# Expert stage in eight pipeline steps with another split of its operations over the engines, and gate logits in column groups

**Profiler page.** How to read it: one execution, slowest core, us unless ns; L and a number is a source line. 1 busy time by engine, 2 the same in 40 slices (tenths; PEclk the granted TensorE clock), 3 DMA queues, 4 the chain that set the end, 5 groups by cost and what they waited for, 6 DMA issues and landing times. The chain is left out here.

```text
span 3626.8 us, 66711 instructions
## 1 busy us (share of the span) xinstructions
PE 2865.1 (79%) x18746; PEld 2253.5 (62%) x18761; DVE 2729.3 (75%) x6281; ACT 1743.7 (48%) x3675; POOL 1456.9 (40%) x1690
## 2 busy tenths in 40 slices
PE   0213555999999824999799969999799999948887
PEld 0211223777776813888699958888566666636665
DVE  7386775888887094444388869999699999959997
ACT  6544674666665202444333312222355555548886
POOL 5105664555553201344266636666222222113322
PEclk9998666999999556999899979999899999979999
DMA  3131112112221303333321110000100000000000
GB/s 96 39 106 67 46 49 61 35 34 33 33 33 14 99 0 104 99 98 98 87 58 58 59 34 20 20 20 20 46 24 23 23 23 23 8 24 24 20 23 27
DMA packets 141547, 164.30 MB, mean 45 GB/s; under 512 B 41616, under 2 KB 124432, under 8 KB 141200
## 3 DMA queue, kind: packets, MB, share of 16 engines
q1 hardware_dynamic: 120336, 105.50, 9.4%
q0 software_dynamic: 21120, 57.70, 6.7%
HBM read 113.86 MB, written 49.28 MB: 45 GB/s over the span
## 5 line engine op out<-in xcount | busy, mean ns | idle before, releaser
L1654 ACT ACTIVATE xattn_probs<-xattn_shifted 128x308 f32<-128x308 f32 x512 | 235.6, 460 | 332.2 <-DVE xattn_shifted L1717 331.4
L1560 PE MATMUL xattn_ps_s<-xattn_k_diag,xattn_q_t 128*128 128x308 f32 x1024 | 350.1, 424 | 0.0
L1567 PE MATMUL xattn_ps_p<-identity,xattn_probs 128*77 128x128 f32 x2048 | 311.9, 275 | 21.0 <-ACT xattn_probs L1654 20.9
L1660 ACT COPY xattn_p_t<-xattn_ps_p 77x512 f32<-77x512 f32 x512 | 290.4, 567 | 20.0 <-PE xattn_ps_p L1567 19.6
L1567 PEld LDWEIGHTS xattn_ps_p<-identity,xattn_probs 128*77 128x77 f32 x2048 | 243.6, 148 | 60.3 <-ACT xattn_probs L1654 43.0
L1479 POOL TENSOR_TENSOR xattn_k_diag<-xattn_k_t,same_head 128x616 f32<-128x616 f32 x128 | 160.7, 1279 | 153.2 <-ACT xattn_k_t L1638 152.5
L2026 PE MATMUL chosen_ps_h<-chosen_w,chosen_x_t 128*128 x816 | 210.4, 406 | 2.2 <-DVE chosen_x_t L2108 1.8
L2220 PE MATMUL shared_ps<-shared_x_t,shared_w 128*128 128x256 f32 x1536 | 196.5, 285 | 1.4 <-DVE shared_x_t L2290 1.4
L2220 PEld LDWEIGHTS shared_ps<-shared_x_t,shared_w 128*128 128x128 f32 x1536 | 190.5, 193 | 1.8 <-DVE shared_x_t L2290 1.8
L2026 PEld LDWEIGHTS chosen_ps_h<-chosen_w,chosen_x_t 128*128 128x128 f32 x816 | 149.2, 189 | 44.5 <-issue 9.6
L1715 DVE TENSOR_REDUCE xattn_top<-xattn_ps_s 128x4 f32<-128x308 f32 x256 | 121.3, 474 | 58.8 <-PE xattn_ps_s L1560 56.3
(11 more groups left out here) (425 smaller groups left out, 8269.7 us busy)
## 6 DMA issues: line engine op xcount, KB each, us to landing
chosen_rows<-chosen_o SPq DMA_DIRECT2D x68, 256.0 KB, 2.2
x_resident<-in_x SPq DMA_DIRECT2D x32, 256.0 KB, 2.7
route_raw<-in_L_attn_gp_w SPq DMA_DIRECT2D x8, 1024.0 KB, 4.9
x_rows<-gates_x_in SPq DMA_DIRECT2D x32, 256.0 KB, 2.1
attention_rows<-linear_out SPq DMA_DIRECT2D x32, 256.0 KB, 2.1
xattn_rows<-attention_rows SPq DMA_DIRECT2D x32, 256.0 KB, 2.7
out<-conv_x_out SPq DMA_DIRECT2D x32, 256.0 KB, 2.1
expert_rows<-experts_o SPq DMA_DIRECT2D x24, 256.0 KB, 2.1
```

Of the source, the lines that this page charges most:

```text
L1560: nc.tensor.matmul(ps_s[g % 2][:, 0:GROUP * SC], q_t[:, p, c, h * P:(h + 1) * P], k_diag[:, p, c, first:first + GROUP, :], start=True, sto ...
L1567: last = nc.tensor.transpose(ps_p[g % 2][0:SC, j * P:(j + 1) * P], probs[:, g % 2, j, :], k.identity[:, :])
L1654: nc.scalar.activation(probs[:, g % 2, :, :], shifted[:, g % 2, :, :], ACT.Exp).then_inc(s_p, 1)
L1660: nc.scalar.copy(p_t[0:SC, gg % 2, :, h * P:(h + 1) * P], ps_p[g % 2][0:SC, :].rearrange("p (n q) -> p n q", n=GROUP)).then_inc(s_pt, 1)
```

**Timings so far.**

| What | Value |
| --- | --- |
| time, median of 3 | 3626.21 us |
| profiled execution, its own time and its span | 3628.55 us, 3626.8 us |
| busy over the span: PE, DVE, ACT, POOL | 79%, 75%, 48%, 40% |
| slices 5 and 6 of 40 (363 to 544 us, within `experts`), busy tenths: PE, DVE, ACT, POOL | 5 5, 7 7, 6 7, 6 6 |
| the same slices, granted TensorE clock | 6 6 tenths |
| slice 14 (1179 to 1269 us, `ffn_logits`): PE busy, granted clock, DMA | 8 tenths, 5 tenths, 99 GB/s at 3 tenths busy |

**Reference program.**

```python
def rmsnorm(x, w, eps):
    return x * jax.lax.rsqrt(jnp.mean(jnp.square(x), axis=-1, keepdims=True) + eps) * w
def act_quant(x):
    scale = 127.0 / jnp.maximum(jnp.max(jnp.abs(x), axis=-1, keepdims=True), 1e-05)
    return jnp.clip(jnp.round(x * scale), -128, 127) / scale
def bitlinear(x, norm_w, w):
    xn = rmsnorm(x, norm_w, BIT_EPS)
    xq = xn + jax.lax.stop_gradient(act_quant(xn) - xn)
    wq = w + jax.lax.stop_gradient(weight_quant(w) - w)
    return xq @ wq.T
def one_expert(w_col, gpn, gpw, dpn, dpw):      # 8 experts, 768 rows of 256 each
...
    h = bitlinear(xin, gpn, gpw)                # 256 -> 2 x 512
    g, y = jnp.split(h, 2, axis=-1)
    out = bitlinear(jax.nn.silu(g) * y, dpn, dpw)   # 512 -> 256
...
scores = jax.nn.softmax((xt @ gate_w.T).astype(jnp.float32), axis=-1)   # 8192 x 256 by 256 x 8
```

**Patch.** In `experts`, the stages have lags 1 to 8 in place of 1 to 4, and the loop is written out in full. The product of gathered rows and norm weights goes from POOL to DVE. Rounding is done by adding a large constant in ACT's scaling and subtracting it in the copy after the transpose, so DVE's two rounding passes are left out and the transposes take f32 in place of bf16. The copy after the first transpose and the scaling of the output go from ACT to DVE, a small product from DVE to POOL, and the copy of gather indices is dropped. More small tiles are double. In `ffn_logits`, four sequences form a group; the gate weights, widened to 32 columns, are the stationary operand in four column groups of TensorE, the logits come out turned and are turned back; POOL's copy is left out and rows are stored from the resident tile, eight stores of 1 MB; ACT and DVE share the copies.

```diff
+        X, XQ, TURN, U, Z, ZQ, TURN2, W = 1, 2, 3, 4, 5, 6, 7, 8
...
-                def product(t, p):
-                    pool.wait_ge(s_xg[p], landed(t, p) * Q)
-                    wait(pool, s_yq, t - 1)
-                    norm = gpn[:, bass.ds((t // PER) * D, D)].unsqueeze(1).to_broadcast([P, Q, D])
-                    nc.gpsimd.tensor_tensor(y[:, p, :, :], xg[:, p, :, :], norm, ALU.mult).then_inc(s_y, 1)
...
+                    pool.wait_ge(s_root, t + 1)
+                    pool.wait_ge(s_deq, t + 1)
+                    wait(pool, s_quant2, t - 1)
+                    nc.gpsimd.tensor_tensor(r2[:, p, :], root[:, :], deq[:, t % AGO, :], ALU.mult).then_inc(s_r2, 1)
+
+                unrolled(ITEMS, [(Z, product2), (0, gather), (Z, root2), (X, root1)])
...
                 def turn(t, p):
-                    pe.wait_ge(s_yi, t + 1)
+                    pe.wait_ge(s_yq, t + 1)
                     wait(pe, s_t, t)
                     for q in range(Q):
                         for c in range(C):
                             last = nc.tensor.transpose(ps_t[:, (q * C + c) * P:(q * C + c + 1) * P],
-                                                       yi[:, q, c * P:(c + 1) * P], k.identity_bf[:, :])
+                                                       yq[:, q, c * P:(c + 1) * P], k.identity[:, :])
...
-                pipeline(pe, ITEMS, [(U, turn), (W, turn2), (U, up), (W, down)])
+                unrolled(ITEMS, [(U, up), (W, down), (TURN, turn), (TURN2, turn2)])
...
                 def copy_t2(t, p):
                     act.wait_ge(s_t2_ps, t + 1)
-                    wait(act, s_down, t)
-                    nc.scalar.copy(zi_t[:, :, :, :].rearrange("p q j n -> p (q j n)"), ps_t2[:, :]).then_inc(s_t2, 1)
-
-                def copy_t(t, p):
-                    act.wait_ge(s_t_ps, t + 1)
-                    wait(act, s_up, t)
-                    nc.scalar.copy(yi_t[:, :, :, :].rearrange("p q c n -> p (q c n)"), ps_t[:, 0:Q * C * P]).then_inc(s_t, 1)
+                    wait(act, s_down, t - 1)
+                    nc.scalar.activation(zi_t[:, p, :, :, :].rearrange("p q j n -> p q (j n)"), ps_t2[:, :, :], ACT.Identity,
+                                         bias=less_magic[:, 0:1]).then_inc(s_t2, 1)
...
-                        last = nc.scalar.activation(yq[:, q, :], y[:, p, q, :], ACT.Copy, scale=quant[:, q:q + 1])
+                        last = nc.scalar.activation(yq[:, q, :], y[:, p, q, :], ACT.Identity, scale=quant[:, p, q:q + 1],
+                                                    bias=k.magic[:, 0:1])
...
-                def output(t, p):
-                    act.wait_ge(s_down, t + 1)
-                    wait(act, s_out[p], landed(t, p) - 16)
-                    for q in range(Q):
-                        last = nc.scalar.activation(o[:, p, q, :], ps_o[:, q * D:(q + 1) * D], ACT.Copy,
-                                                    scale=deq2[:, p, q:q + 1])
-                    last.then_inc(s_o, 1)
-
-                pipeline(act, ITEMS, [(Z, squares2), (U, copy_t), (X, squares), (W, copy_t2), (U, silus), (Z, quantise2),
-                                      (W, output), (X, quantise)])
+                act.wait_ge(s_set, 2)
+                unrolled(ITEMS, [(Z, squares2), (X, squares), (U, silus), (ZQ, quantise2), (TURN2, copy_t2),
+                                 (XQ, quantise)])
...
-                def place(t, p):
-
-                    wait(dve, s_xg[p], (landed(t, p) - 16) * Q)
-                    v.tensor_copy(index[:, p, :], source[:, bass.ds(t * Q, Q)]).then_inc(s_index, 1)
...
+                def copy_t(t, p):
+                    dve.wait_ge(s_t_ps, t + 1)
+                    wait(dve, s_up, t - 1)
+                    v.tensor_scalar(yi_t[:, p, :, :, :].rearrange("p q c n -> p (q c n)"), ps_t[:, :], MAGIC, None,
+                                    ALU.subtract).then_inc(s_t, 1)
+
+                def product(t, p):
+                    if t == 0:
+                        dve.wait_ge(s_w, 32)
+                    dve.wait_ge(s_xg[p], landed(t, p) * Q)
+                    wait(dve, s_yq, t - 1)
+                    e = t // PER
+                    norm = gpn[:, e * D:(e + 1) * D].unsqueeze(1).to_broadcast([P, Q, D])
+                    v.tensor_tensor(y[:, p, :, :], xg[:, p, :, :], norm, ALU.mult).then_inc(s_y, 1)
...
-                def integers(t, p):
-                    dve.wait_ge(s_yq, t + 1)
-                    wait(dve, s_t_ps, t)
-                    v.tensor_scalar(yi[:, :, :], yq[:, :, :], MAGIC, MAGIC, ALU.add, ALU.subtract).then_inc(s_yi, 1)
...
-                    chain_b.link(v.tensor_tensor(r2[:, :], r2[:, :], deq[:, p, :], ALU.mult))
...
+                def output(t, p):
+                    dve.wait_ge(s_down, t + 1)
+                    dve.wait_ge(s_deq2, t + 1)
+                    wait(dve, s_out[p], landed(t, p) - 16)
+                    v.tensor_tensor(o[:, p, :, :], ps_o[:, :].rearrange("p (q d) -> p q d", q=Q),
+                                    deq2[:, t % AGO, :].unsqueeze(2).to_broadcast([P, Q, D]), ALU.mult).then_inc(s_o, 1)
+
+                unrolled(ITEMS, [(ZQ, sizes2), (X, product), (XQ, sizes), (U, hidden), (Z, variance2), (X, variance), (W, output), (TURN, copy_t)])
...
+    GROUP = 4
+    COLS = P // GROUP
+    N = B // GROUP
...
-                def store(t, p):
-                    sp.wait_ge(s_x, t + 1)
-                    sp.dma_start(x_rows[bass.ds(t * S, S), :].rearrange("(h p) d -> p h d", p=P),
-                                 x_in[:, p, :, :]).then_inc(s_st[p], 16)
-
-                pipeline(sp, B, [(0, store)])
-                for p in range(2):
-                    sp.wait_ge(s_st[p], landed(B - 2 + p, p))
-
-            @block.gpsimd
-            def _(pool):
-                def take_x(t, p):
-                    wait(pool, s_xt_ps, t - 1)
-                    wait(pool, s_st[p], landed(t, p) - 16)
-                    nc.gpsimd.tensor_copy(x_in[:, p, :, :].rearrange("p h d -> p (h d)"),
-                                          k.x[:, bass.ds(t * H * D, H * D)]).then_inc(s_x, 1)
-
-                pipeline(pool, B, [(0, take_x)])
+                for i in range(N):
+                    rows = GROUP * S
+                    sp.dma_start(x_rows[i * rows:(i + 1) * rows, :].rearrange("(t p) d -> p t d", p=P),
+                                 k.x[:, i * GROUP * H * D:(i + 1) * GROUP * H * D].rearrange("p (t d) -> p t d", d=D)).then_inc(s_st, 16)
+                sp.wait_ge(s_st, 16 * N)
...
+                def turn_x(i, p):
+                    for j in range(GROUP):
+                        wait(pe, s_xt_odd if j % 2 else s_xt_even, (i - 1) * GROUP // 2 + j // 2 + 1)
+                        for c in range(C):
+                            for h in range(H):
+                                at_x = ((i * GROUP + j) * H + h) * D + c * P
+                                last = nc.tensor.transpose(ps_x[j][:, c * S + h * P:c * S + (h + 1) * P],
+                                                           k.x[:, at_x:at_x + P], k.identity[:, :])
+                        last.then_inc(s_xt_ps, 1)
+
+                def project(i, p):
+                    pe.wait_ge(s_xt_even, (i + 1) * GROUP // 2)
+                    pe.wait_ge(s_xt_odd, (i + 1) * GROUP // 2)
+                    wait(pe, s_lt, i - 1)
                     for c in range(C):
-                        for h in range(H):
-                            last = nc.tensor.transpose(ps_x[p][:, c * S + h * P:c * S + (h + 1) * P],
-                                                       x_in[:, p, h, c * P:(c + 1) * P], k.identity[:, :])
-                    last.then_inc(s_xt_ps, 1)
-
-                def project(t, p):
-                    pe.wait_ge(s_xt, t + 1)
-                    wait(pe, s_l, t - 1)
+                        for j in range(GROUP):
+                            last = nc.tensor.matmul(ps_l[p][j * COLS:(j + 1) * COLS, 0:S], wide[:, c, :], x_t[:, p, j, c, :],
+                                                    start=(c == 0), stop=(c == C - 1), tile_position=(0, j * COLS),
+                                                    skip_group_check=True)
+                    last.then_inc(s_l_ps, 1)
+
+                def turn_back(i, p):
+                    pe.wait_ge(s_lt, i + 1)
+                    wait(pe, s_l, i)
                     for h in range(H):
-                        for c in range(C):
-                            last = nc.tensor.matmul(ps_l[p][:, h * E:(h + 1) * E], x_t[:, p, c, h * P:(h + 1) * P],
-                                                    wg[:, c, :], start=(c == 0), stop=(c == C - 1))
-                    last.then_inc(s_l_ps, 1)
-
-                pipeline(pe, B, [(0, turn_x), (1, project)])
+                        last = nc.tensor.transpose(ps_t[:, h * P:(h + 1) * P], l_t[:, h * P:(h + 1) * P], k.identity[:, :])
+                    last.then_inc(s_t_ps, 1)
+
```

(60 more changed lines are left out.)

169 lines of the change are left out of this document (79 added, 90 removed).

**After the run.** New time over old: 0.9731, so faster.

| What | Before | After |
| --- | --- | --- |
| time, median | 3626.43 us | 3529.43 us (3523.95 to 3530.65) |
| ratio after to before, 95% interval | | 0.9731 (0.9714 to 0.9748) |
| profiled execution, span | 3626.8 us | 3528.7 us |
| first gather of the phase behind the experts | 588.4 us | 531.1 us |
| softmax behind the gate logits starts | 1270.8 us | 1169.4 us |

The kernel is 97 us faster. The phases are divided by barriers, so the trace of each kernel gives the shares: 588.4 - 531.1 = 57.3 us come from the experts, (1270.8 - 1169.4) - (1181.2 - 1123.2) = 43.4 us from the gate logits (1181.2 and 1123.2 us are the issues of the gate weights' load). Some 3 us were lost again later, which was not followed.

What follows compares the result with a forecast made beforehand. It took engine-to-engine waits through single buffers to bound the experts and TensorE the gate logits. Savings of 45 us (55 less 10) and 33 us, together 78 us, gave 3548 us, 8 times in 10 between 3522 and 3588.

Steps and rivals of the forecast that it cites:

- The pace of the experts: Experts stage: from 11.0 to 8.6 us per item, 55 us less over 23 intervals; net 45 us after fill and drain.
- fill and drain: Experts stage: filling and draining eight stages in place of four costs about 10 us.
- DVE's new passes: Experts stage: DVE gains three passes over 512 columns, estimated at about 0.6 us each.
- ACT falls to "about 7" us: Experts stage: with 0.58 us of copy and 0.94 us of output scaling moved off, ACT falls to about 7 us.
- With eight stages most hand-overs get a whole step, so I expect 8.6 us per item: Experts stage: the deeper pipeline gives most engine-to-engine hand-overs a whole step, bringing 11.0 us per item to 8.6 us.
- by waits from engine to engine through single buffers: Experts stage before the change: no engine is full, so such waits set the pace of 11.0 us per item.
- The gate logits: Gate logits stage: TensorE is the limit; some 79 us fall to 46 us, 33 us less.
- a higher clock: Gate logits stage: a TensorE clock above half takes 10 us off 56 us, leaving 46 us.
- The other side: Experts TensorE stays low-clocked at 11 us per item, fill costs 10 us, gate logits take 82 us: about 3640 us; slower: 0.03.

**Why the prediction was right, and where its reason was wrong.**

The kernel took 3529.43 us; forecast were 3548 us, between 3522 and 3588 us. Of the forecast 78 us, 45 were to come from the experts and 33 from the gate logits; measured were 57.3 and 43.4 us, and some 3 us were lost elsewhere. The main cause of the 97 us: an item of the experts takes 8.13 in place of 10.92 us (57 us for the phase), for the most part because DVE and ACT have fewer and other passes, and the gate logits' matmuls take 256 moving columns in four column groups, at the full clock for most of the stage, in place of 8 columns at half clock (43 us).

- **The pace of the experts: near in size, by luck.** Forecast were 8.6 us per item and 10 us more for fill and drain; measured were 8.13 us, and 10.4 us more from the last item to the next phase. The reason given for 8.6 us failed (next point), so that the number came near is luck. The 11.0 us of before, from the first scaling of the first item to the second of the last, are 10.92 us by one row per item; a first item 3.7 us earlier was not in the sum. DVE's new passes took 0.68 to 0.69 us where 0.6 us was estimated. That ACT falls to "about 7" us does not follow from its rows: 70% of 10.92 us less the 1.52 us moved off it is 6.1 us; it measured 65.83 of 80 us, 6.7 us per item, as its scaling got dearer.
- **The step that failed: "With eight stages most hand-overs get a whole step, so I expect 8.6 us per item".** With the stages of the changed kernel put back to four lags, its lists in the order of before and all else kept, an item took 8.31 us and the kernel 3519.43 us, 10 us less than with eight lags. The depth, with the order that goes with it, gives 0.18 us per item and costs 12 us in draining. So the gain does not need the depth; most of it is in the split of the work.
- **Which part of the split.** On the kernel before, an item took 10.92 us; with DVE's rounding passes alone removed 9.92 us (3603.69 us); with the copy and the output scaling alone moved from ACT to DVE 10.37 us (3619.45 us); with both 9.54 us (3598.16 us); with both, and DVE's copy of two indices put behind the copy out of PSUM, 9.07 us (3586.45 us). Loops written out alone give 0.23 us. So 1.85 of the 2.61 us down to four lags are shown; 0.76 us stay undivided among the written-out loops, the doubled tiles, the dropped index copy and the product on DVE.
- **What the prediction did not see in the trace that it had.** It took the rounding passes at 1.53 and 1.13 us for work; their shortest runs were 0.42 and 0.68 us, and the rest was DVE held up until POOL's product of 2.34 us was over. That the pace is set "by waits from engine to engine through single buffers" left this out. With eight lags the hold-up is not removed, it moves: a DVE product of two columns takes 1.63 in place of 0.16 us. Hence the product of the gathered rows may stand on either engine there: put back on POOL, the kernel took 3528.28 us and DVE was as busy as with it (77.37 against 77.27 of 80 us). With four lags that product of two columns is at 0.16 us and DVE busy 65.10 of 80 us, and an item still takes 8.31 us. So the hold-up alone does not set the pace, and what does at four lags stays open.
- **The gate logits: right in mechanism, the price of a matmul and the clock each too small.** Forecast were 46 us for the stage, of which a higher clock took off 10 us; matmuls and transposes ran from 1125.1 to 1160.6 us, about 36 us. The 128 transposes went from 34.8 to 18.9 us; 16 of them took 3.47 us in the second group and 1.97 us from the third on. The matmuls were estimated at 9 us, at the price of transposes at half clock, and were busy for 9.4 us; that this agrees is luck. In the first group, at a granted clock of 0.50, a group's matmuls took 1.93 us, 15 us for eight groups; from the third on, at 1.00, they took 1.07 us. With the matmuls one after another on all columns a group took 3.69 in place of 1.07 us and the phase 17.4 us more. The remaining 26 us lie with the turned operands, the clock that was granted with them and the copies and stores; no run divides them.
- **The other side did not come.** It was that f32 transposes keep TensorE at its low clock and that the column groups run one after the other. The granted clock in the experts rose from 0.70 to 0.87, and the groups ran side by side.

The Trainium skill, "TensorEngine Tiling (Array Packing)", section "Performance Considerations", names this swap of stationary and moving operand with four column tiles for a small free dimension. The trace fits the four tiles: 3.69 / 1.07 = 3.4.

**What to carry to other kernels.**

Read the shortest time of an operation beside its mean before counting it as work: 1.53 against 0.42 us was a wait on another engine, and in two runs here taking the held-up operation away handed that wait, whole or in part, to the next one in the list. While POOL works on a long product, give DVE operations that read PSUM; a change of order alone gave 0.47 us per item here. A deeper pipeline has to be tried by itself: here the same split of the work was 10 us faster with half the steps and the lists in their former order.

**What the runs showed of the hardware that was not expected.**

- DVE operations with all operands in SBUF, the reduction apart, were held up by POOL's products of 512 and 1024 columns, however small they were: a copy of two indices took 2.10 us and ended 0.03 us after POOL's product, against 0.15 us elsewhere; a product of two columns took 1.66 us. A copy out of PSUM took its 0.69 us within POOL's product. The reduction of a single SBUF operand kept to 1.20 to 1.22 us, also where POOL's products began during it. During POOL's roots of two columns (0.69 us) no hold-up showed: with four lags the product of two columns took 0.16 us within one. The Trainium skill, "SBUF — State Buffer", section "Who interferes with whom", says that the second of the two fully blocks where DVE has two SBUF inputs or a mode that takes both ports, and that a reduction never does. The trace agrees for POOL's long products, with DVE operations of two columns too (2.10 and 1.66 us), and for the reduction.
- In the gate logits of the kernel before TensorE was busy for 77.93 of 78 us, with matmuls of 8 columns and weight loads between them, at a granted clock of 0.50 (1.2 GHz). In the kernel after, with matmuls of 256 columns, it was 0.50 in the first 6 us and 1.00 (2.4 GHz) from the third group on; with the same matmuls one after another it was 0.96 over the whole stage. Why the clock rose is not shown. The stretches of the kernel after:

```profile
1125.00:1131.00 6.00, 5.05 (x32) 3.96 (x32) 1.41 (x3) 1.17 (x2) 0.00 (x0) 0.50 1.09 386
...
1135.00:1161.00 26.00, 20.80 (x224) 15.36 (x222) 10.13 (x21) 9.65 (x19) 0.00 (x0) 1.00 0.49 171
```

The columns are stretch and length in us, busy time of PE, PE's weight loads, DVE, ACT and POOL, granted clock, DMA share, GB/s.

- ACT's scaling took 806 ns per 512 columns as Identity with a bias, 717 ns as Copy without one.
